# The last batch's normalised rows in a buffer of their own, over the second output buffer of the experts

### What is the reference?

```python
x = x + attention(layernorm(x), Wq, Wk, Wv)          # softmax over the tokens of a batch
xf = layernorm(x).reshape(T, D)                      # T = 4096, D = 256
shared = silu(xf @ Sg) * (xf @ Su) @ Sd
probs = softmax(xf @ Wr)                             # 16 experts
topk_p, topk_i = top_k(probs, 2)
routed = sum over both chosen experts e of topk_p * (silu(xf @ Wg[e]) * (xf @ Wu[e]) @ Wd[e])
out = x + routed + shared
```

### What does the change do?

Batch 7 (`B - 1`) has a buffer `xn2_last`, placed where `cy1` lies (and a little beyond it, into a pad). What wrote to or read from `xn2[1]` for batch 7 uses it: the layer norm on ScalarE and VectorE, the four extra columns, the transposes and the scatters. ScalarE's and VectorE's waits for batch 5's scatters ahead of batch 7's normalising are gone. Ahead of the first write to `cy[1]`, in quad 1, ScalarE waits for all of the odd batches' scatters, batch 7's among them. The rows' destinations stay in `slot[1]`, with the wait that it had.

```diff
         xn2 = [sb(f"xn2_{i}", [P, NT, XW]) for i in range(2)]
+        places["over cy1"] = places["late rows"] - 4 * D * 4
+        xn2_last = place(attn_area, "over cy1", "xn2_last", [P, NT, XW])
+
+        def xn2_of(i, par):
+
+            return xn2_last if isinstance(i, int) and i == B - 1 else xn2[par]
...
-                g.tensor_copy(xn2[par][:, :, D], token_no[:, :]).then_inc(S["token_cp"], 1)
+                g.tensor_copy(xn2_of(i, par)[:, :, D], token_no[:, :]).then_inc(S["token_cp"], 1)
...
-                                         xn2[par][:, c % NT, :], None).then_inc(S[f"scattered{par}"], 16)
+                                         xn2_of(i, par)[:, c % NT, :], None).then_inc(S[f"scattered{par}"], 16)
...
-                    dst, done = xn2[par], "xn2_ready"
-
-                    if not isinstance(i, int) or i >= 2:
+                    dst, done = xn2_of(i, par), "xn2_ready"
+
+                    if not isinstance(i, int) or 2 <= i < B - 1:
                         act.wait_ge(S[f"scattered{par}"], (i - par) * (8 * K * NT))
...
             def c_y(q, m, tiles=4):
 
+                if isinstance(q, int) and q == 1:
+                    act.wait_ge(S["scattered1"], 8 * K * NT * B)
                 if at_least(q, 2):
...
             last_shift(second, "ln1")
-            dve.wait_ge(S["scattered1"], 8 * K * NT * (B - 2))
             hold("ln1", B)
             for j in range(NT // 2, NT):
-                last = v_.tensor_scalar(xn2[1][:, j, 0:D], x[:, B - 1, j, :], rstd[1][:, j:j + 1], shift[1][:, j:j + 1],
+                last = v_.tensor_scalar(xn2_last[:, j, 0:D], x[:, B - 1, j, :], rstd[1][:, j:j + 1], shift[1][:, j:j + 1],
                                         ALU.mult, ALU.add)
...
-                transposes(xn2[par], bank[at:at + 2], "t2")
+                transposes(xn2_of(i, par), bank[at:at + 2], "t2")
```

More of the change, by code:

```diff
@@ L1060, in route_b @@
                 dve.wait_ge(S["rt_sum"], i + 1)
-                v_.reciprocal(xn2[par][:, :, D + 2], gate_sum[:, :]).then_inc(S["rt_best"], 1)
-                v_.tensor_copy(xn2[par][:, :, D + 1], top_no[:, :, 0]).then_inc(S["rt_best"], 1)
+                v_.reciprocal(xn2_of(i, par)[:, :, D + 2], gate_sum[:, :]).then_inc(S["rt_best"], 1)
+                v_.tensor_copy(xn2_of(i, par)[:, :, D + 1], top_no[:, :, 0]).then_inc(S["rt_best"], 1)
                 dve.wait_ge(S["rt_rowpick"], i + 1)
@@ L1067, in route_b @@
                 dve.wait_ge(S["rt_best"], 3 * i + 2)
-                v_.tensor_tensor(xn2[par][:, :, D + 3], over_exp[:, NT * E:NT * E + NT], xn2[par][:, :, D + 2], ALU.mult)\
+                v_.tensor_tensor(xn2_of(i, par)[:, :, D + 3], over_exp[:, NT * E:NT * E + NT], xn2_of(i, par)[:, :, D + 2],
+                                 ALU.mult)\
                     .then_inc(S["rt_best"], 1)
```

### Where does the old version spend its time?

One profiled execution on the slowest core, in us unless ns is written; L12 is line 12 of the kernel. 1 busy time (PEld: TensorE's weight loads), 2 busy tenths in 40 slices (PEclk: granted clock), 3 DMA queues, 4 the chain that ended last, 5 costly groups with the idle time before them and its releaser, 6 DMA issues.

```text
span 372.8 us, 8629 instructions
## 1 busy us (share of the span) xinstructions
PE 365.5 (98%) x2626; PEld 334.7 (90%) x2627; DVE 263.5 (71%) x780; ACT 222.3 (60%) x465; POOL 220.1 (59%) x260
## 2 busy tenths in 40 slices
PE   8999999999999999999989999999999999999995
PEld 7889898898988889898868999999999999888885
DVE  4877697878879887876788975565565565347885
ACT  2774948749395683937546466766766766522221
POOL 3102416777677766756778757677676777716252
PEclk9999999999999999999999999999999999999999
DMA  6998993541707145773669868865655675779994
GB/s 210 382 315 239 285 387 123 199 171 59 304 8 296 71 155 212 268 288 108 222 227 320 289 197 251 283 186 160 190 183 157 207 242 195 270 269 415 415 411 156
DMA packets 44562, 86.93 MB, mean 233 GB/s; under 512 B 6634, under 2 KB 31343, under 8 KB 42737
## 3 DMA queue, kind: packets, MB, share of 16 engines
q1 hardware_dynamic: 36560, 68.02, 53.4%
q0 software_dynamic: 6864, 16.93, 12.2%
q10 hardware_dynamic: 1104, 1.58, 1.2%
HBM read 48.19 MB, written 42.40 MB: 243 GB/s over the span
## 4 chain that ended last, share of the span: by engine, by line
PE 48%; ACT 2%; DMA 2%; DVE 1%; POOL 1%; issue 0%; DVEq 0%; POOLq 0%; ACTq 0%
PE bank L1447 38%; PE bank L1754 4%; PE bank L1780 2%; DMA rows_by_expert<-xn,slot 2%; PE bank L1592 1%; ACT xn L732 1%; ACT prob L763 1%; DVE top_no L1028 0%; DVE dh_lo_early L939 0%; PE bank L1454 0%; ACT pT_hi L713 0%; POOL rstd L601 0%; PE bank L1636 0%; POOL rows_by_expert L622 0%; PE bank L1496 0%
## 5 line engine op out<-in xcount | busy, mean ns | idle before, releaser
L677 POOL DMA_INDIRECT y_by_token<-cy,dest x79 | 77.8, 985 | 33.7 <-issue 19.1
L622 POOL DMA_INDIRECT rows_by_expert<-xn,slot x64 | 63.4, 990 | 22.0 <-issue 20.9
L732 ACT ACTIVATE xn<-x,shift,rstd 128x256 f32 (+1 forms) x58 | 30.2, 591 | 40.9 <-POOL shift L603 37.3
L1447 PE MATMUL bank<-we_hi,cxT_hi 128*128 (+1 forms) x158 | 46.1, 292 | 0.0
L1447 PE MATMUL bank<-we_hi,cxT_lo 128*128 (+1 forms) x158 | 44.5, 281 | 0.0
L1447 PE MATMUL bank<-we_lo,cxT_hi 128*128 (+1 forms) x158 | 44.3, 281 | 0.0
L885 ACT ACTIVATE csilu<-bank 128x256 f32<-128x256 f32 (+1 forms) x40 | 15.2, 382 | 32.3 <-PE bank L1447 31.3
L901 ACT ACTIVATE cy<-bank,gate 128x256 f32<-128x256 f32 x79 | 31.0, 476 | 4.5 <-DMA y_by_token<-cy,dest 1.6
L939 DVE TENSOR_TENSOR chT_lo<-bank,chT_hi 128x512 fp32r<-128x512 f32 (+1 forms) x20 | 13.7, 684 | 26.7 <-ACT chT_hi L713 25.2
L1447 PE MATMUL bank<-v_hi,pT_hi 128*128 128x256 f32 x112 | 32.3, 288 | 0.0
L1447 PE MATMUL bank<-v_lo,pT_hi 128*128 128x256 f32 x112 | 31.6, 283 | 0.0
(11 more groups left out here) (272 smaller groups left out, 1197.5 us busy)
## 6 DMA issues: line engine op xcount, KB each, us to landing
cx<-rows_by_expert SPq DMA_DIRECT2D x76, 130.0 KB
y<-y_by_token SPq DMA_DIRECT2D x16, 512.0 KB, 11.6
we_hi_dram<-we_hi_part SPq DMA_DIRECT2D x7, 768.0 KB, 4.6
x_dram<-x SPq DMA_DIRECT2D x8, 512.0 KB, 3.2
x<-in_L_attn_x SPq DMA_DIRECT2D x7, 512.0 KB, 7.6
x2T_dram<-x2T_a SPq DMA_DIRECT2D x3, 1024.0 KB
we_hi<-we_hi_dram SPq DMA_DIRECT2D x1, 3072.0 KB, 11.0
rows_by_expert<-pads SPq DMA_DIRECT2D x1, 2080.0 KB
```

Source lines behind the costliest of these rows:

```text
L622: g.indirect_dma_start(rows_by_expert, bass.IndirectOffsetOnAxis(ap=slot[par][:, c:c + 1], axis=0), xn2[par][:, c % NT, :], None).then_inc ...
L677: g.indirect_dma_start(y_by_token, bass.IndirectOffsetOnAxis(ap=dest[m][:, s:s + 1], axis=0), cy[m % 2][:, s, :], None, bounds_check=2 * T ...
L732: last = a.activation(dst[:, j, 0:D], src, ACT.Identity, bias=shift[k][:, j:j + 1], scale=rstd[k][:, j:j + 1])
L1447: last = t_.matmul(dst, l, r, start=(n == 0), stop=(n == 3 * len(terms) - 1))
```

### What were the times without the change?

| what | value |
|---|---|
| time, median of 3 runs | 374.79 us (374.68 to 375.24) |
| the profiled execution's own time | 374.58 us |
| its span in the trace | 372.8 us |
| TensorE matmul (PE) busy | 365.5 us, 98% |
| VectorE (DVE) busy | 263.5 us, 71% |
| ScalarE (ACT) busy | 222.3 us, 60% |
| GpSimd (POOL) busy | 220.1 us, 59% |
| scatters of rows to the experts (L622, 64 of them) on POOL | 63.4 us, 990 ns each |

### What did the forecast say?

TensorE, busy 98% of the span, was taken to bound the kernel; closing its gap ahead of batch 7's transposes gave 374.79 - 1.2 = 373.6 us, 8 times in 10 between 373.0 and 374.5 us.

### Did it help?

New time over old: 0.9969, so close to no change.

The changed kernel takes 373.72 us (median of 22 runs; the kernel before, in the same comparison, 374.81 us). The ratio is 0.9969 with a 95% interval from 0.9959 to 0.9979: faster by about 1.2 us, 0.8 to 1.5 us by the interval (the medians themselves are 1.09 us apart). The span of the profiled execution falls from 372.8 to 371.7 us.

What follows compares the result with a forecast made beforehand.

Steps and rivals of the forecast that it cites:

- the way it comes about: Ahead of batch 7's transposes: without the wait for batch 5's scatters, TensorE's whole 1.22 us idle gap goes, reaching the end.
- 1.00 us was allowed for it: Batch 7's normalised rows: VectorE needs 1.00 us for its half after the second shift ends at 190.75 us, ready about 191.8.
- the 0.2 us foretold: Batch 7's transposes: the rows come only 0.2 us ahead of TensorE, which ends its earlier work at 192.03 us.
- both engines' waits matter: Batch 7's rows: ScalarE and VectorE both began only when batch 5's scatters had landed, after idling 3.56 and 1.35 us.
- The size of the gap, 1.22 us: TensorE's idle time ahead of batch 7's transposes; all 1.22 us was to go, and no more.
- what follows moves along, and from the experts on TensorE never waits: After batch 7's transposes: transposed rows, router and first quads' gathers move up, so the 1.2 us gain reaches the end.
- The gathers of the first quads: After batch 7's rows: foretold to move along with them; not moving up in full might leave half the gain.
- The added wait of ScalarE: Ahead of the second output buffer's first write: met 2.5 us early, SyncE's gathers at 220.21 us, quad 1's outputs at 222.75.
- the slower way that was feared: Quad 1's outputs: batch 7's scatters land some 8 us later, TensorE stands some 2 us, about 375.8 us; slower: chance 0.06.

### Why was the prediction right, and where its steps were off?

The main cause: ScalarE and VectorE held batch 7's normalised rows back until batch 5's scatters had landed, because the two batches shared a buffer, and TensorE stood still for it. With a buffer of its own the wait is gone, and the kernel takes 373.72 us in place of 374.81 us. With the two waits put back and the new buffer kept it took 375.36 us against 375.07 us of the kernel before, a ratio of 1.0007 (0.9992 to 1.0021) where the changed kernel has 0.9969 (0.9959 to 0.9979): the whole gain, as far as these intervals tell, comes from the wait.

- The time (373.6 us foretold, 373.72 us measured) and the way it comes about were right: TensorE is the engine that is never idle for long, the rows of batch 7 are ready 0.3 us ahead of the transposes (191.55 against 191.82 us), and a gap closed there reaches the end. VectorE's half took 0.74 us where 1.00 us was allowed for it, so the rows came a little earlier ahead of TensorE than the 0.2 us foretold.
- That both engines' waits matter was right. With VectorE's wait alone put back the kernel took 375.25 us, ratio 1.0012 (0.9997 to 1.0028), although ScalarE, which had 3.56 us of idle time to VectorE's 1.35 us, was free. In its trace 0.53 us of the gain were lost to that wait at the transposes and 0.74 us more at ScalarE's DMA issues described below.
- The size of the gap, 1.22 us, was one trace's, and an idle time. From the start of the matmul ahead to the start of the transposes it was 1.61 us in that trace and 0.24 us in the changed kernel's, 1.37 us less. And the scatters do not land after the same time in each execution: the last one took 6.31 us from its issue in the kernel before, 5.32 us with both waits put back, 5.74 us with VectorE's alone and 5.78 us in the kernel before with ScalarE's four pad copies (DMAs that fill up the tails of experts' rows) issued by SyncE, and TensorE's gap was 1.61, 0.62, 0.77 and 1.07 us. Against the 0.24 us without a wait, it was thus worth 0.4 to 1.4 us in an execution. The forecast read its 1.2 us off one execution with a late landing. That it came so close to the measured 1.2 us is in part luck: between these two traces the gap shrank by 0.15 us more than foretold, and the loss of the next point, 0.4 us, works the other way. Four executions are too few to say what the wait costs on average; the measured difference of the two kernels, 1.2 us with 0.8 to 1.5 us by its interval, is what says it.
- The step "what follows moves along, and from the experts on TensorE never waits" missed. The lead was 1.47 us at 202.6 us and 1.07 us at the first matmul of quad 1. There ScalarE's silu of quad 0 stands behind the issues of the four pad copies on its own queue; the last three took 3.00 us in the changed kernel and 2.62 us before. They began 1.46 us earlier than before and the silu only 1.07 us. With these copies issued by SyncE the two kernels go from 0.98 us apart at batch 7's transposes to 1.00 us at quad 1, so this queue is what took the 0.4 us back. In the trace of before it showed only as 0.18 us of waiting in TensorE's weight loads. Part of the lead lost in that trace need not be lost in each: with both waits put back the issue took 2.96 us too.
- The gathers of the first quads did not move along either in that trace. They began at 194.54 us before and at 194.90 us after, since SyncE, which had the rows 1.6 us earlier, then waited 2.0 us for the store of batch 7's residual rows to land. That landing varies too: in the changed kernel with its pad copies moved, the wait was 1.0 us and the gathers began at 193.99 us. It cost nothing: TensorE takes the gathered rows at 201.45 us without idle time.
- The added wait of ScalarE, foretold to be met 2.5 us early, costs nothing: the outputs of quad 1 start at 221.70 us right behind the instruction ahead of them, 2.6 us after SyncE's gathers, which wait for the same scatters. So the slower way that was feared, with batch 7's scatters landing some 8 us later and TensorE standing for 2 us, did not come about (its 375.8 us is 0.2 us more than 373.6 and its 2 us add up to).

### What carries over to other kernels?

When two stages share a buffer only because there are two of them, look for the last use of each: the first batch that waits for a slow reader can take memory that has not come into use yet, at the price of a wait where that memory does come into use, and that price is read from the slack there. Free every engine that writes the buffer, since the consumer waits for the last of them. Size a wait on a DMA from several executions, by start-to-start gaps of the engine that stands still, and follow the lead mark by mark behind it: the next place where another queue had been just in time is where part of it stays.

### What did the runs show of the hardware?

The landing of the indirect scatters was long and uneven here: 5.32 to 6.31 us from the start of the issue of the last of eight to the end of the wait for them, in four executions of kernels that do the same work up to there. The issue itself is 0.96 us of this, on GpSimd. The Trainium skill, "DMA: Bandwidth & Descriptors", section "Anatomy of one DMA — SWDGE (gpsimd) path", gives a fit of 2.0 us plus bytes over 436e3 for one DMA that GpSimd issues, with most of the 2.0 us put down to the wait for the write's confirmation. An estimate by that fit, for 128 rows of 1,040 bytes, is 2.3 us. The traces show more than twice that, and about twice even without the 0.96 us of the issue, while the core's DMA engines moved 250 GB/s (188 to 194 us of the kernel before); the measurement decides. No run here has the same scatter without other transfers, so how much of the difference they make is not shown.

GpSimd can shut VectorE out. In the kernel before, VectorE's two subtractions for the low halves of the shared layer's hidden rows, which read two tiles in SBUF, took 2.86 us as a pair beside GpSimd's subtraction for the weights' low halves; in the changed kernel they were over before GpSimd began, and took 1.29 us. Timeline of the kernel before, then of the changed one:

```profile
195.58 1.86 POOL L636 TENSOR_TENSOR we_lo<-we_raw,we_hi 128x768 fp32r<-128x768 f32 x1
...
195.75 2.86 DVE L939 TENSOR_TENSOR dh_lo<-dh,dh_hi 128x512 fp32r<-128x512 f32 x2
```

```profile
194.29 1.29 DVE L947 TENSOR_TENSOR dh_lo<-dh,dh_hi 128x512 fp32r<-128x512 f32 x2
...
195.84 1.85 POOL L642 TENSOR_TENSOR we_lo<-we_raw,we_hi 128x768 fp32r<-128x768 f32 x1
```

GpSimd's instruction ended at 197.44 us and VectorE's pair at 198.61 us, 1.17 us later, which is nearly the 1.29 us that the pair takes alone: VectorE made next to no headway until GpSimd was done. With both waits put back VectorE began its pair 0.81 us ahead of GpSimd (194.63 against 195.44 us), and the pair still took 3.22 us and ended 0.55 us after GpSimd: its first half got through, the second was held. GpSimd's instruction took 1.85 to 1.86 us each time. This agrees with the Trainium skill, "SBUF — State Buffer", section "Who interferes with whom", which states that a VectorE instruction with two SBUF inputs contends with a GpSimd instruction that reads SBUF, and that the pair of ports they share is an exclusive lock. An earlier start in the rows did not keep VectorE going: in the kernel before with its pad copies moved, the first of the two subtractions began 0.35 us ahead of GpSimd's (195.32 against 195.67 us) and still took 2.76 us. TensorE did not wait for these halves in either kernel (they were needed at 199.69 and 198.22 us), so the time does not show it.

TensorE's granted clock fell after the longest stand. In the profiled execution of the changed kernel with its pad copies issued by SyncE, TensorE stood for 2.17 us up to 227.24 us, and from 228 to 231 us its granted clock was 0.50, the lower level of 1.2 GHz; from 232 us on it was 1.00 again. Its transposes of gathered rows began at 219.33, 227.24 and 234.43 us, 7.91 and 7.19 us apart, where the changed kernel has 5.58 and 5.59 us (219.83, 225.41 and 231.00 us): the stand cost 2.33 us and the slow stretch behind it 1.60 us more. After the 1.22 us ahead of batch 7's transposes in the kernel before, the clock stayed at 1.00. Of the twelve executions of that changed kernel the three longest (376.86 to 378.03 us) have a mean granted clock of 0.994 to 0.995 and the others at least 0.998.
